# Hidden stage in two halves, turns two groups ahead, and indirect transfers without a cleared tile between them

**Profiler page.** How to read it: one execution, slowest core, us unless ns; L and a number is a source line. 1 busy time by engine, 2 the same in 40 slices (tenths; PEclk the granted TensorE clock), 3 DMA queues, 4 the chain that set the end, 5 groups by cost and what they waited for, 6 DMA issues and landing times.

```text
span 843.4 us, 14389 instructions
## 1 busy us (share of the span) xinstructions
PE 602.8 (71%) x3844; PEld 501.1 (59%) x3844; DVE 425.9 (51%) x1045; ACT 334.2 (40%) x657; POOL 655.2 (78%) x1052
## 2 busy tenths in 40 slices
PE   6867657798989798978899898988367704775000
PEld 3456436676986688667857895878367603664000
DVE  4645654575465666667565756477423401233111
ACT  2223112253553575355634563465125502353111
POOL 1060088687888888888888888888888888888885
PEclk9977876998999899999998999799767866896555
DMA  2598041334542754275328442644154414433111
GB/s 73 116 267 315 1 119 47 97 108 126 163 121 67 162 139 135 55 187 138 109 57 193 119 118 66 162 107 124 47 126 98 118 48 118 100 93 80 36 37 28
DMA packets 168871, 93.20 MB, mean 111 GB/s; under 512 B 99680, under 2 KB 152928, under 8 KB 168800
## 3 DMA queue, kind: packets, MB, share of 16 engines
q1 hardware_dynamic: 151632, 66.71, 30.3%
q0 software_dynamic: 16384, 25.20, 11.1%
q10 hardware_dynamic: 784, 0.39, 0.2%
HBM read 45.06 MB, written 47.19 MB: 109 GB/s over the span
## 4 chain that ended last, share of the span: by engine, by line
POOL 52%; PE 24%; issue 9%; DVE 7%; DMA 4%; ACT 2%; POOLq 0%; SPq 0%; ACTq 0%; DVEq 0%
POOL sums L513 22%; POOL rows_scratch L495 15%; POOL idle L480 11%; PE wide_ps L1019 4%; PE h_ps L1150 3%; PE y_ps L1167 2%; POOL kexp L513 2%; POOL hx L513 2%; PE turn_ps L1135 2%; DMA rows_all<-rows_scratch 1%; PE wide_ps L1039 1%; PE wide_ps L1111 1%; PE hidT_ps L1160 1%; DMA hx<-xi_scratch 1%; PE wide_ps L1025 1%
## 5 line engine op out<-in xcount | busy, mean ns | idle before, releaser
L495 POOL DMA_INDIRECT rows_scratch<-z_parts,place x256 | 250.9, 980 | 42.4 <-issue 35.5
L513 POOL DMA_INDIRECT sums<-y_scratch,place x224 | 215.6, 963 | 36.2 <-issue 28.1
L480 POOL MEMSET idle<- 128x192 f32 x512 | 140.7, 275 | 50.9 <-DVE place L943 41.6
L1150 PE MATMUL h_ps<-w_hi,rowsT 128*128 x384 | 120.2, 339 | 63.4 <-issue 38.4
L958 DVE SCALAR_TENSOR_TENSOR twice_y<-tanh,h_ps 128x512 f32<-128x512 f32 x96 | 65.8, 685 | 177.7 <-ACT tanh L608 171.3
L1150 PEld LDWEIGHTS h_ps<-w_hi,rowsT 128*128 128x128 f32 x384 | 81.8, 213 | 76.1 <-issue 74.6
L600 ACT ACTIVATE rowsT<-turn_ps 128x512 fp32r<-128x512 f32 x96 | 57.5, 599 | 149.6 <-PE turn_ps L1135 149.4
L1167 PE MATMUL y_ps<-w_sb,hidT_all 128*128 x768 | 107.5, 286 | 11.8 <-ACT hidT_all L616 11.7
L1167 PEld LDWEIGHTS y_ps<-w_sb,hidT_all 128*128 128x128 f32 x768 | 101.3, 204 | 24.4 <-issue 23.9
L1150 PE MATMUL h_ps<-w_lo,rowsT 128*128 x384 | 110.9, 311 | 0.0
L608 ACT ACTIVATE tanh<-h_ps 128x512 f32<-128x512 f32 x96 | 57.3, 597 | 116.1 <-PE h_ps L1150 114.4
(11 more groups left out here) (251 smaller groups left out, 924.3 us busy)
## 6 DMA issues: line engine op xcount, KB each, us to landing
rows_all<-rows_scratch SPq DMA_DIRECT2D x96, 256.0 KB
y_scratch<-twice_y SPq DMA_DIRECT2D x96, 128.0 KB
rows_scratch<-tanh SPq DMA_DIRECT2D x3, 3072.0 KB, 19.4
xi_scratch<-xi SPq DMA_DIRECT2D x16, 256.0 KB, 3.3
rows_scratch<-z_parts,place POOLq DMA_INDIRECT x256
hx<-xi_scratch SPq DMA_DIRECT2D x14, 256.0 KB
sums<-y_scratch,place POOLq DMA_INDIRECT x224
out<-sums SPq DMA_DIRECT2D x56, 64.0 KB
```

The lines of the kernel that those rows point to most:

```text
L480: gp.memset(idle[:, :], 0.0).then_inc(S["idled"], 1)
L495: gp.indirect_dma_start(rows_dram[n], bass.IndirectOffsetOnAxis(ap=place[m % RING][:, r, j:j + 1], axis=0), z_parts[m % 2][:, j // 2, j % ...
L513: gp.indirect_dma_start(y_of[r][apart(m)][:, j // 2, j % 2, :], None, y_dram[m % 3], bass.IndirectOffsetOnAxis(ap=place[m % RING][:, r, j: ...
L1150: mm = te.matmul(h_ps[:, j * 256:(j + 1) * 256], rowsT[g % 2][:, j * P:(j + 1) * P], w[:, bass.ds(e, 1), :, :].rearrange("d a n h -> d (a ...
```

**Timings so far.**

| what | value |
|---|---|
| profiled execution | 845.15 us, span 843.4 us |
| TensorE matmuls busy | 602.8 us (71%) |
| VectorE busy | 425.9 us (51%) |
| ScalarE busy | 334.2 us (40%) |
| GpSimd busy | 655.2 us (78%) |
| chain that ended last, by engine | POOL 52%, PE 24%, issue 9%, DVE 7%, DMA 4%, ACT 2% |
| mean granted clock of TensorE | 0.844 of full |

**Task.**

```python
h = tokens(x, W, b, pos_embed)                       # (16, 1024, 64)
h = h + attention(layernorm(h), ...)                 # 8 heads, softmax of keys and queries
z = layernorm(h)
probs = softmax(z @ gate_w + gate_b)                 # 16 experts
top_probs, top_idx = top_k(probs, 2)                 # divided by their sum
hidden = silu(z @ w1[e]) * (z @ w2[e])               # for the two experts of a token; 128 hidden values
h = h + sum_over_two(gate * (hidden @ w3[e]))
```

**Change tried.** GpSimd no longer clears a tile ahead of each indirect transfer. TensorE turns group g + 2 in the step in which it projects group g (it was g + 1), and does the second projection of group g - 2 there (it was g - 1). The first projection signals after each half of a group (two tiles); the tanh and the two products are done and signalled by halves too. ScalarE's copies of turned rows and of y stand at the head of a step. Loads of rows, stores of y, gathers and sums move by one step in the schedule. The diff, cut to its core:

```diff
-GATHER = (36, 49, 62, 75, 88, 101, 108, 120)
-SUMS = [...] + [[113, 114, 115, 116], [119, 119, 120, 120], [121, 122, 123, 124]]
+GATHER = (37, 49, 62, 75, 88, 101, 109, 121)
+SUMS = [...] + [[114, 115, 116, 117], [120, 120, 121, 121], [122, 123, 124, 125]]
+HALVES = (slice(0, GROUP // 2), slice(GROUP // 2, GROUP))
 # sync
-                if 0 <= g + 2 < GROUPS_ALL:
-                    load_rows(g + 2)
-                if 0 <= g - 2 < GROUPS_ALL:
-                    store_y(g - 2)
+                if 0 <= g + 3 < GROUPS_ALL:
+                    load_rows(g + 3)
+                if 0 <= g - 3 < GROUPS_ALL:
+                    store_y(g - 3)
 # gpsimd
-            def pause():
-                wait(pool, "idled", pauses[0])
-                gp.memset(idle[:, :], 0.0).then_inc(S["idled"], 1)
-                pauses[0] += 1
 # in scatter and in gather
                 for r in range(2):
-                    pause()
                     gp.indirect_dma_start(...)
-                    wait(pool, "rowsT_ps_ready", s - LAG + 1)
+                    wait(pool, "rowsT_ps_ready", min(s - LAG + 2, GROUPS_ALL))
 # scalar
             def activate(g):
-                wait(act, "h_done", g + 1)
-                wait(act, "twice_done", g)
-                sc.activation(tanh[:, :, :], ...[:, :, 0, :], ACT.Tanh, scale=0.5).then_inc(S["tanh_done"], 1)
+                for i, j in enumerate(HALVES):
+                    wait(act, "h_done", 2 * g + i + 1)
+                    wait(act, "twice_done", 2 * g + i - 1)
+                    sc.activation(tanh[:, j, :], ...[:, j, 0, :], ACT.Tanh, scale=0.5).then_inc(S["tanh_done"], 1)
+                if 0 <= g + 1 < GROUPS_ALL:
+                    turn(g + 1)
+                if 0 <= g - 3 < GROUPS_ALL:
+                    copy_y(g - 3)
                 for m, k in steps_at(s):
                     attend(m, k)
-                if 0 <= g - 2 < GROUPS_ALL:
-                    copy_y(g - 2)
                 if 0 <= g < GROUPS_ALL:
                     activate(g)
                 if 0 <= g - 1 < GROUPS_ALL:
                     copy_hidT(g - 1)
-                if 0 <= g + 1 < GROUPS_ALL:
-                    turn(g + 1)
 # vector, multiply(g): both scalar_tensor_tensor of 128x512
+                for i, j in enumerate(HALVES):
+                    wait(dve, "tanh_done", 2 * g + i + 1)
+                    wait(dve, "hid_done", 2 * g + i - 1)
+                    ve.scalar_tensor_tensor(twice[:, j, :], ...).then_inc(S["twice_done"], 1)
+                    wait(dve, "twice_done", 2 * g + i + 1)
+                    ve.scalar_tensor_tensor(hid[g % 2][:, j, :], ...).then_inc(S["hid_done"], 1)
 # tensor, project_in(g)
-                wait(pe, "hid_done", g)
-                for j, e in enumerate(experts[g]):
+                for i, half in enumerate(HALVES):
+                    wait(pe, "hid_done", 2 * g + i - 1)
+                    for j in range(half.start, half.stop):
 ...
+                    mm.then_inc(S["h_done"], 1)
 # tensor, order of a step
-                if 0 <= g + 1 < GROUPS_ALL:
-                    turn(g + 1)
+                if 0 <= g + 2 < GROUPS_ALL:
+                    turn(g + 2)
+                if 0 <= g - 2 < GROUPS_ALL:
+                    project_out(g - 2)
                 for m, k in steps_at(s):
                     attend(m, k + 0.5)
-                if 0 <= g - 1 < GROUPS_ALL:
-                    project_out(g - 1)
```

More of the change, by code:

```diff
@@ L63 @@
 SCATTER = (16, 22, 29, 43, 56, 69, 82, 95)
-GATHER = (36, 49, 62, 75, 88, 101, 108, 120)
-SUMS = [[42 + 14 * m + q for q in range(4)] for m in range(5)] + [[113, 114, 115, 116], [119, 119, 120, 120], [121, 122, 123, 124]]
+GATHER = (37, 49, 62, 75, 88, 101, 109, 121)
+SUMS = [[42 + 14 * m + q for q in range(4)] for m in range(5)] + [[114, 115, 116, 117], [120, 120, 121, 121], [122, 123, 124, 125]]
 STORED = 2
@@ L217, in vit_kernel @@
         place = [sb(f"place{n}", [P, 2, COLS], U32) for n in range(RING)]
-        idle = sb("idle", [P, 192])
         rows_all = sb("rows_all", [P, 3, GROUP, 2, E])
@@ L266, in vit_kernel @@
             rowsT_ps_ready rowsT_ready h_done tanh_done twice_done hid_done hidT_ps_ready hidT_ready y_done y_ready
-            part_ready gated_ready result_ready idled""".split()
+            part_ready gated_ready result_ready""".split()
         S = {n: sem(n) for n in names}
@@ L473, in split_experts @@
                                      ALU.subtract).then_inc(S["experts_ready"], 1)
-            pauses = [0]
-            def pause():
-                wait(pool, "idled", pauses[0])
-                gp.memset(idle[:, :], 0.0).then_inc(S["idled"], 1)
-                pauses[0] += 1
             def scatter(m, j):
@@ L598, in turn @@
                 wait(act, "rowsT_ps_ready", g + 1)
-                wait(act, "h_done", g - 1)
+                wait(act, "h_done", 2 * (g - 1))
                 sc.activation(rowsT[g % 2][:, :], turn_ps[:, :], ACT.Copy).then_inc(S["rowsT_ready"], 1)
             def activate(g):
-                wait(act, "h_done", g + 1)
-                wait(act, "twice_done", g)
                 if g == 0:
@@ L607, in activate @@
                         act.wait_ge(rows_zeroed[n], 16)
-                sc.activation(tanh[:, :, :], h_ps[:, :].rearrange("p (j n h) -> p j n h", j=GROUP, n=2)[:, :, 0, :],
-                              ACT.Tanh, scale=0.5).then_inc(S["tanh_done"], 1)
+                for i, j in enumerate(HALVES):
+                    wait(act, "h_done", 2 * g + i + 1)
+                    wait(act, "twice_done", 2 * g + i - 1)
+                    sc.activation(tanh[:, j, :], h_ps[:, :].rearrange("p (j n h) -> p j n h", j=GROUP, n=2)[:, j, 0, :],
+                                  ACT.Tanh, scale=0.5).then_inc(S["tanh_done"], 1)
             def copy_hidT(g):
@@ L947, in find_owners @@
                 if m >= 3:
-                    wait(dve, "h_done", GROUPS * (m - 2))
+                    wait(dve, "h_done", 2 * GROUPS * (m - 2))
                 ve.tensor_scalar(owner[m % 3][:, :], sides[second(m)][0:1, 258:258 + TILES], float(EXPERTS - 1), None,
@@ L952, in multiply @@
             def multiply(g):
-                wait(dve, "tanh_done", g + 1)
-                wait(dve, "hid_done", g)
                 if g == 0:
@@ L957, in multiply @@
                 halves = h_ps[:, :].rearrange("p (j n h) -> p j n h", j=GROUP, n=2)
-                ve.scalar_tensor_tensor(twice[:, :, :], tanh[:, :, :], 1.0, halves[:, :, 0, :], ALU.add, ALU.mult).then_inc(S["twice_done"], 1)
-                wait(dve, "twice_done", g + 1)
                 wait(dve, "hidT_ps_ready", g - 1)
-                ve.scalar_tensor_tensor(hid[g % 2][:, :, :], twice[:, :, :], 0.5, halves[:, :, 1, :], ALU.mult, ALU.mult).then_inc(S["hid_done"], 1)
+                for i, j in enumerate(HALVES):
+                    wait(dve, "tanh_done", 2 * g + i + 1)
+                    wait(dve, "hid_done", 2 * g + i - 1)
+                    ve.scalar_tensor_tensor(twice[:, j, :], tanh[:, j, :], 1.0, halves[:, j, 0, :], ALU.add, ALU.mult).then_inc(S["twice_done"], 1)
+                    wait(dve, "twice_done", 2 * g + i + 1)
+                    ve.scalar_tensor_tensor(hid[g % 2][:, j, :], twice[:, j, :], 0.5, halves[:, j, 1, :], ALU.mult, ALU.mult).then_inc(S["hid_done"], 1)
             def sum_up(m, q):
@@ L1146, in project_in @@
                 wait(pe, "rowsT_ready", g + 1)
-                wait(pe, "hid_done", g)
-                for j, e in enumerate(experts[g]):
[L1149 to L1152, removed]
+                for i, half in enumerate(HALVES):
+                    wait(pe, "hid_done", 2 * g + i - 1)
+                    for j in range(half.start, half.stop):
+                        for w, first in ((w_hi, True), (w_lo, False)):
+                            mm = te.matmul(h_ps[:, j * 256:(j + 1) * 256], rowsT[g % 2][:, j * P:(j + 1) * P],
+                                           w[:, bass.ds(experts[g][j], 1), :, :].rearrange("d a n h -> d (a n h)"), start=first, stop=not first)
+                    mm.then_inc(S["h_done"], 1)
             def turn_hidden(g):
-                wait(pe, "hid_done", g + 1)
+                wait(pe, "hid_done", 2 * g + 2)
                 wait(pe, "hidT_ready", g)
```

**Effect.** The edit saved 6.2% of the run time.

The changed kernel takes 793.2 us against 845.2 us in the same runs: the ratio is 0.9385, 95% interval 0.936 to 0.941. That is faster, by 52 us, but not by the 120 us of the forecast, and it lies above the range. The profiled span went from 843.4 to 792.5 us, 50.9 us less.

A forecast was written before the change was run, and what follows sets the result against it. GpSimd's 512 transfers with their clearings were taken to bound the kernel; without clearings GpSimd would allow about 695 us, TensorE 710 us. With perhaps 25 us of thin stretches, about 5 us at the end and unsized gains: 724 us, range 685 to 785.

The forecast's parts named there:

- GpSimd sets the end, and the clearings lie on its path: GpSimd's 512 indirect transfers, each behind a clearing of an unused tile, bound the kernel; the clearings take 140.7 us in all.
- If the issue gap stays, one transfer takes 0.97 + 0.16 = 1.13 us: On GpSimd without clearings, the 0.16 us issue gap was assumed to stay, giving 579 us for 512 transfers.
- the forecast's own sum: GpSimd alone: first transfer at about 105 us, 579 us for 512 transfers, some 11 us after: about 695 us.
- Before that TensorE takes over: TensorE's 602.8 us of work need about 663 us; with 32 gathers (some 36 us) and 11 us of ending, 710 us.
- a better clock in stretches that ran at 0.76: In stretches running at clock 0.76, a better clock was to give some of the time back; no size given.
- a few us per pair at best: Halves, earlier turns and later second projection shorten TensorE's waits for VectorE and ScalarE, a few us per pair of images.
- 5 us at the end: The reordering of TensorE's work was to cost one more step at the kernel's end, about 5 us.
- The shorter waits that the forecast did expect: TensorE was to wait less for VectorE and ScalarE, a few us per pair of images at best.
- The fear that transfers without a clearing between them would each last 1.45 us: Transfers queue or take VectorE's memory access: about 870 us; strongest way to a slower kernel (slower by over 1%: chance 0.07).

**Why the prediction was right in its sign and wrong in its size.**

**GpSimd sets the end, and the clearings lie on its path: right.** With the clearings alone taken out, the kernel took 787.6 us against 846.4 us (ratio 0.930). That is the main cause of the measured 52 us: removing the clearing ahead of each of 512 indirect transfers brings 59 us, and the rest of the change takes 6 to 8 us back (793.2 against 787.6 us without the clearings, 854.4 against 846.4 us with them).

**"If the issue gap stays, one transfer takes 0.97 + 0.16 = 1.13 us": this is the step that failed.** The 0.16 us of idle time between a clearing and the next transfer were taken for the whole cost of issue. The traces show 0.30 us from the end of one transfer to the start of the next when nothing is between them, and 0.30 us again with a clearing of 0.12 us put between them (that kernel took 796.8 us, the changed one 793.2; their intervals overlap). A clearing of 0.27 us with 0.16 us behind it is 0.43 us. So taking it out saves 0.43 - 0.30 = 0.13 us a transfer, not 0.27: about 67 us for 512, not 140.7. With the measured 0.30 the forecast's own sum reads 105 us of start, 512 x 1.28 = 655 us and 11 us behind the last transfer, 771 us instead of 695. The sum also left out GpSimd's waits ahead of the scatters of the second and the third pair, 9.0 us before and 23.6 us after the change; with them it comes to 795 us, where 793.2 were measured.

The Trainium skill, "Perfetto Trace Analysis", section "DMA Instruction — SWDGE (GPSIMD)", says that the end which the profiler reports is the writing of the last descriptor, and that the processor finishes the instruction after that. No run here shows how much of the 0.30 us that is; the gap itself stands in the trace of every kernel here without the 0.27 us clearing.

**"Before that TensorE takes over", at 710 us: wrong.** From 253 to 784 us no gap of GpSimd in the changed kernel is longer than 0.70 us, and it runs 40 transfers in 50 us whether TensorE is busy for 45.4 us or for 28.7; TensorE stood still for 27.5 us up to 667.6 us for rows that GpSimd had only just scattered. At 1.25 us a transfer GpSimd remained the slower one, and it was the first error that made the limit of TensorE look near. Whether that limit lies at 710 us no run shows. The way from there to the forecast of 724 us can't be redone either, as two of its terms have no size; one of them, a better clock in stretches that ran at 0.76, is not seen in the window it was read from: from 650 to 700 us the mean granted clock was 0.76 before and 0.75 after.

**The reordering of TensorE would save "a few us per pair at best" and cost 5 us at the end: wrong in sign.** With the clearings put back, the reordering alone made the kernel slower, 854.4 us against 846.4 us (ratio 1.0084). GpSimd's waits ahead of the scatters of the second and the third pair were 9.0 us before; they are 16.0 us with the clearings alone taken out and 23.6 us in the whole change, so 7.6 us of them are the reordering's, all in the first wait. The reason is shown: the turn of group 0, moved up a step, stands in TensorE's order ahead of the ranking of the second pair, without which GpSimd has no places for that pair, and waits 7.50 us there for scattered rows. With only that first turn a step later the kernel took 784.0 us instead of 793.2, and GpSimd's waits fell to 14.0 us. The 5 us at the end did not come: from the end of the last transfer to the end of the span 8.1 us pass, and before the change 8.2. The shorter waits that the forecast did expect are partly there (TensorE's wait for the copies of the hidden values, 11.7 us ahead of the second projection, has gone from the page), but they lie on an engine that does not set the end.

**The fear that transfers without a clearing between them would each last 1.45 us, for about 870 us in all: not seen.** Their means went from 980 and 963 ns to 990 and 965 ns. (With 1.45 us from transfer to transfer the forecast's own sum gives 105 + 742 + 11 = 858 us, not 870.)

**What to carry to other kernels.**

When an instruction is to be taken out of a saturated engine's loop, the saving is the old period less the new one, and the new gap between its neighbours need not be the gap that stood behind the removed instruction (here 0.30 us, not 0.16); part of the next instruction's issue may have run inside it. Work placed ahead in an in-order queue should be looked at in its first turn of the loop, where what it needs has just been produced: there it can hold up everything behind it, including what feeds the engine that sets the end. And a chain of waits that changes engines at a gap of ordinary length has found a tie, and the engine that it goes on to need not be the limiter: here the limiter is the engine whose gaps, over hundreds of microseconds, are never longer than usual, though it counts as busy for only 37.9 of 50 us.

**What the runs showed of the hardware.**

- Between two indirect transfers of GpSimd 0.30 us pass in which the profile shows nothing, in the changed kernel, in the kernel before with its clearings taken out, with the first turn a step later, and with a short clearing; a clearing of 128x8 (0.12 us) runs inside that time, while one of 128x192 (0.27 us) leaves 0.16 us behind it and so stretches it to 0.43 us.
- After some long waits the start is slower still, and there too the clearing's length does not matter. With the reordering and the clearings of 128x192, 0.67 us pass from the start of the clearing to that of the transfer (164.08 to 164.75); with clearings of 128x8 it is 0.66 us, as GpSimd's timeline shows:

```profile
163.28 0.10 POOL L482 MEMSET idle<- 128x8 f32 x1 [15.00 <-issue]
163.94 0.97 POOL L497 DMA_INDIRECT rows_scratch<-z_parts,place  x1 [0.56 <-issue]
```

It is not so after every long wait: after the first one, of 42 us, 0.43 us pass before the change (105.39 to 105.82) and 0.28 us with the short clearing (106.07 to 106.35). What GpSimd does in these times, and what makes the difference, the runs don't tell.
